# Attention heads: keys, values and block products move from the single PSUM banks to the rotation of the score pairs

**Profiler page.** One profiled execution on the slowest core, in us unless ns is written; L12 is line 12 of the kernel. 1 busy time (PEld: TensorE's weight loads), 2 busy tenths in 40 slices (PEclk: granted clock), 3 DMA queues, 4 the chain that ended last, 5 costly groups with the idle time before them and its releaser, 6 DMA issues. The chain is left out here.

```text
span 3845.0 us, 49304 instructions; the slowest of 8 cores (3833.1 to 3845.0 us)
## 1 busy us (share of the span) xinstructions
PE 3376.5 (88%) x17144; PEld 1586.9 (41%) x17144; DVE 1241.7 (32%) x2147; ACT 888.0 (23%) x1700; POOL 356.6 (9%) x643
## 2 busy tenths in 40 slices
PE   7999987777777776377769999999999999999998
PEld 3444444444444443133324444444444444444443
DVE  2335446565565655133331111110212111110114
ACT  1220016566666655200000011110000111110001
POOL 1000001111111111000000000000000000000000
PEclk9999999999999999588879999999999999999999
DMA  9112210000000000611125444444666655454444
GB/s 162 32 21 35 37 29 3 7 7 5 7 3 7 5 3 1 196 66 66 66 76 100 77 77 77 77 76 76 117 133 142 121 121 99 88 99 77 88 87 138
DMA packets 87418, 259.77 MB, mean 68 GB/s; under 512 B 9168, under 2 KB 19536, under 8 KB 85008
## 3 DMA queue, kind: packets, MB, share of 16 engines
q0 software_dynamic: 55088, 195.68, 28.7%
q1 hardware_dynamic: 28640, 48.36, 3.9%
q10 hardware_dynamic: 3456, 12.58, 1.0%
HBM read 393.01 MB, written 33.55 MB: 111 GB/s over the span
## 5 line engine op out<-in xcount | busy, mean ns | idle before, releaser
L926 PE MATMUL pF<-OX,fw 128*128 128x512 bf16 x5632 | 1217.6, 379 | 9.6 <-DMA fw<-gate_l 9.6
L926 PEld LDWEIGHTS pF<-OX,fw 128*128 128x128 bf16 x5632 | 551.4, 98 | 675.3 <-issue 12.0
L943 PE MATMUL pF<-fw,h_fm 128*128 128x512 bf16 x2656 | 573.6, 379 | 0.0
L996 DVE SCALAR_TENSOR_TENSOR h_fm<-pF,ups_sb,sil 128x512 bf16<-128x512 f32 x176 | 132.0, 751 | 1070.8 <-PE pF L926 1069.3
L943 PEld LDWEIGHTS pF<-fw,h_fm 128*128 128x128 bf16 x2656 | 259.9, 98 | 313.4
L728 PE MATMUL pOP<-ow_bf,OX 128*128 128x512 bf16 x1024 | 274.6, 437 | 109.7 <-DVE ow_bf L768 63.1
L970 ACT ACTIVATE sil<-pF,gates_sb 128x512 f32<-128x512 f32 x176 | 120.8, 687 | 1061.9 <-PE pF L926 1061.5
L583 ACT ACTIVATE E<-pD,astat 128x1024 bf16<-128x1024 f32 (+7 forms) x384 | 335.7, 874 | 81.0 <-DVE astat L631 65.2
L519 PE MATMUL pM<-Dg,E 128*128 128x128 bf16 x2176 | 215.9, 230 | 113.8 <-ACT PT L571 52.9
L502 PE MATMUL pD<-kfm,OX 128*128 128x512 bf16 (+3 forms) x640 | 225.7, 353 | 84.9 <-ACT E L583 83.7
L628 DVE TENSOR_REDUCE astat<-pD 128x1 f32<-128x1024 f32 (+7 forms) x256 | 252.8, 987 | 91.2 <-PE pD L507 88.4
(11 more groups left out here) (125 smaller groups left out, 2104.2 us busy)
## 6 DMA issues: line engine op xcount, KB each, us to landing
fw<-gate_l POOLq DMA_DIRECT2D x88, 512.0 KB, 5.5
fw<-up_l POOLq DMA_DIRECT2D x88, 512.0 KB, 5.3
fw<-down_q POOLq DMA_DIRECT2D x88, 512.0 KB, 5.2
xst<-x POOLq DMA_DIRECT2D x16, 1024.0 KB, 6.4
qbw<-qb_t POOLq DMA_DIRECT2D x24, 384.0 KB, 4.5
Qp<-xq POOLq DMA_DIRECT2D x16, 512.0 KB, 14.1
stage<-ow_l SPq DMA_DIRECT2D x32, 256.0 KB, 4.6
stg_a<-ow_l ACTq DMA_DIRECT2D x16, 512.0 KB, 4.9
```

Source lines behind the costliest of these rows:

```text
L926: mm = pe.matmul(P[b][:], ring[n % R][:, d * 128:(d + 1) * 128], OX[:, d * S + c0:d * S + c0 + HT], start=(d == 0), stop=(d == DC - 1))
L943: mm = pe.matmul(P[tc][:], h_fm[:, ii * GT + tc * 128:ii * GT + (tc + 1) * 128], ring[n % R][:, i4 * 512:(i4 + 1) * 512], start=(ii == 0), ...
```

**Timings so far.**

| what | value |
|---|---|
| median of 3 runs | 3847.76 us (3845.69 to 3850.0) |
| profiled execution: its own time | 3846.6 us |
| profiled execution: span of the slowest core | 3845.0 us |
| spans of the 8 cores | 3833.1 to 3845.0 us |
| TensorE matmul busy over the span | 3376.5 us (88%) |
| VectorE, ScalarE, GpSimd busy | 1241.7, 888.0, 356.6 us |
| 1200 to 1350 us (heads): PE, DVE, ACT busy | 113.34, 91.66, 93.84 of 150 us |
| granted TensorE clock, same stretch | 0.93 |

**Reference program.**

```python
kv = rmsnorm(ckv, kv_a_ln_w) @ kv_b_w.T          # latent 512 -> keys and values of 16 heads
kv = kv.reshape(B, S, H, NOPE + VD).transpose(0, 2, 1, 3)
k_nope, v = (kv[..., :NOPE], kv[..., NOPE:])
...
scores = jnp.einsum('bhqd,bhkd->bhqk', query, key_s) * SCALE
causal = jnp.tril(jnp.ones((S, S), bool))
scores = jnp.where(causal[None, None], scores, -jnp.inf)
probs = jax.nn.softmax(scores.astype(jnp.float32), axis=-1).astype(query.dtype)
attn = jnp.einsum('bhqk,bhkd->bhqd', probs, v)
attn = attn.transpose(0, 2, 1, 3).reshape(B, S, H * VD)
return attn @ o_w.T
...
x = _layernorm(x + _L0_attn_ref(x, ...), axis=-1)
x = _layernorm(x + _L0_ffn_ref(x, ...), axis=-1)
```

**Change tried.** Keys, values and a block's output now take a whole pair of `pD` each, in one rotation of three with the scores; keys and values come in pieces of 1024 columns, half as many. Each user of a pair waits for the copy or the exponential that frees the use three places earlier. The two `pM` banks take the transpose groups in strict turns. The order on TensorE within a slot moves: the first half of a block's product stands behind the third group of transposes and its second half is last. The slots in which keys and values are made change too.

```diff
@@ -401,14 +401,14 @@
         def keys_at(s):
 
             h, i = s // TC + 1, s % TC
-            return [(h, (i - 2) // 4)] if h < H and i % 4 == 2 else []
+            return [(h, i // 8)] if h < H and i % 8 == 4 else []
 
         def values_at(s):
 
-            first = (0, 1, 3, 4, 5, 7, 8, 9)
+            first = (0, 2, 5, 8)
             p, i = s // (2 * TC) + 1, s % (2 * TC)
             return ([(0, first.index(s))] if s in first else []) + (
-                [(p, (i - 13) // 2)] if p < H // 2 and i in range(13, 29, 2) else [])
+                [(p, (i - 14) // 4)] if p < H // 2 and i in (14, 18, 22, 26) else [])
 
         def block_at(s):
 
@@ -418,16 +418,28 @@
         SLOTS = 4 * (H * NP - 1) + 8
 
 
-        bank_of, b = {}, 0
-        for j in range(NP):
-            bank_of["k", 0, j] = j % 2
+        place, freed_by = {}, []
+
+        def takes(key, sem, count):
+            place[key] = len(freed_by)
+            freed_by.append((sem, count))
+
+        for j in range(2):
+            takes(("k", 0, j), k_out, j + 1)
         for s in range(SLOTS):
-            r = s - 3
-            units = [(r, g) for g in range(ngr[r % TC])] if 0 <= r < ROWS else []
-            units += [("k", *u) for u in keys_at(s)] + [("v", *u) for u in values_at(s)]
-            for u in units:
-                b = 1 if block_at(s) is not None else 1 - b
-                bank_of[u] = b
+            if s < ROWS:
+                takes(("s", s, 0), expd, seg0(s) + 1)
+                if nseg[s % TC] == 2:
+                    takes(("s", s, 1), expd, seg0(s) + 2)
+            if block_at(s) is not None:
+                takes(("o", block_at(s)), o_out, block_at(s) + 1)
+            for h, j in keys_at(s):
+                takes(("k", h, j), k_out, 2 * h + j + 1)
+            for p, j in values_at(s):
+                takes(("v", p, j), v_out, 4 * p + j + 1)
+
+        def pair_of(*key):
+            return pD[place[key] % 3]
 
         with nc.Block(no_gpsimd_drain=True) as blk:
             @blk.gpsimd
@@ -440,10 +452,10 @@
                     gp.tensor_scalar_mul(Dg[r % ND][:], cI[:], stat[:, c0 + 5:c0 + 6]).then_inc(diag, 1)
 
                 def load_weights(h):
-                    after(gp, kprod, NP * (h - 1))
+                    after(gp, kprod, 2 * (h - 1))
                     gp.dma_start(out=kw[h % 2][:], in_=io["kvbk_l"][h]).then_inc(kw_in[h % 2], 16)
                     if h % 2 == 0:
-                        after(gp, vprod, 8 * (h // 2 - 1))
+                        after(gp, vprod, 4 * (h // 2 - 1))
                         gp.dma_start(out=vw[(h // 2) % 2][:], in_=io["kvbv_p"][h // 2]).then_inc(vw_in[(h // 2) % 2], 16)
 
                 gp.dma_start(out=kpe[1][64:128, :], in_=kpe[0][0:64, :]).then_inc(khi_in, 16)
@@ -457,53 +469,53 @@
 
             @blk.tensor
             def _(pe):
-                freed = [None, None]
-
-                def take_bank(b):
-                    if freed[b] is not None:
-                        pe.wait_ge(*freed[b])
-                    return b
+                t_freed = []
+
+                def take_pair(*key):
+                    n = place[key]
+                    if n >= 3:
+                        pe.wait_ge(*freed_by[n - 3])
+                    return pD[n % 3]
 
                 def keys(h, j):
-                    b = take_bank(bank_of["k", h, j])
+                    pair = take_pair("k", h, j)
                     pe.wait_ge(kw_in[h % 2], 16 * (h // 2 + 1))
-                    for l in range(LATC):
-                        mm = pe.matmul(pM[b][:], kw[h % 2][:, l * 128:(l + 1) * 128],
-                                       c_fm[:, l * S + j * 512:l * S + (j + 1) * 512],
-                                       start=(l == 0), stop=(l == LATC - 1))
+                    for c in (0, 512):
+                        for l in range(LATC):
+                            mm = pe.matmul(pair[:, c:c + 512], kw[h % 2][:, l * 128:(l + 1) * 128],
+                                           c_fm[:, l * S + j * 1024 + c:l * S + j * 1024 + c + 512],
+                                           start=(l == 0), stop=(l == LATC - 1))
                     mm.then_inc(kprod, 1)
-                    freed[b] = (k_out, h * NP + j + 1)
 
                 def values(p, j):
-                    b = take_bank(bank_of["v", p, j])
+                    pair = take_pair("v", p, j)
                     pe.wait_ge(vw_in[p % 2], 16 * (p // 2 + 1))
-                    for t in (2 * j, 2 * j + 1):
+                    for i in range(4):
+                        t = 4 * j + i
                         for l in range(LATC):
-                            mm = pe.matmul(pM[b][:, (t % 2) * 256:(t % 2 + 1) * 256],
+                            mm = pe.matmul(pair[:, i * 256:(i + 1) * 256],
                                            c_fm[:, l * S + t * 128:l * S + (t + 1) * 128],
                                            vw[p % 2][:, l * 256:(l + 1) * 256],
                                            start=(l == 0), stop=(l == LATC - 1))
                     mm.then_inc(vprod, 1)
-                    freed[b] = (v_out, p * 8 + j + 1)
 
                 def scores(r, g):
                     h, qc = r // TC, r % TC
                     if r >= ROWS or g >= nseg[qc]:
                         return
-                    k, pch, i = kfm[h % 2], h % 8, seg0(r) + g
+                    k, pch, pair = kfm[h % 2], h % 8, take_pair("s", r, g)
                     if r == 8 * TC:
                         pe.wait_ge(khi_in, 16)
                         pe.wait_ge(khi_zero, 1)
-                    after(pe, expd, i - 2)
                     for c in range(g * 1024, g * 1024 + width(qc, g), 512):
                         n = min(512, (qc + 1) * 128 - c)
-                        bank = pD[i % 3][:, c - g * 1024:c - g * 1024 + n]
-                        pe.wait_ge(k_out, h * NP + c // 512 + 1)
+                        bank = pair[:, c - g * 1024:c - g * 1024 + n]
+                        pe.wait_ge(k_out, 2 * h + c // 1024 + 1)
                         pe.matmul(bank, OX[:, h * S + qc * 128:h * S + (qc + 1) * 128], k[:, c:c + n],
                                   start=True, stop=False)
                         if c + n == (qc + 1) * 128:
                             o = qc * 128 - g * 1024
-                            pe.matmul(pD[i % 3][:, o:o + 128], cI[:], cMask[:], start=False, stop=False)
+                            pe.matmul(pair[:, o:o + 128], cI[:], cMask[:], start=False, stop=False)
                         mm = pe.matmul(bank, Qp[:, pch * S + qc * 128:pch * S + (qc + 1) * 128],
                                        kpe[h // 8][:, c:c + n], start=False, stop=True)
                     mm.then_inc(score, 1)
@@ -513,13 +525,16 @@
                     if not 0 <= r < ROWS or g >= ngr[r % TC]:
                         return
                     qc = r % TC
-                    b = take_bank(bank_of[r, g])
+                    m = gr0(r) + g
+                    b = m % 2
                     pe.wait_ge(diag, r + 1)
+                    if m >= 2:
+                        pe.wait_ge(*t_freed[m - 2])
                     for kt in range(4 * g, min(4 * g + 4, qc + 1)):
                         mm = pe.matmul(pM[b][:, (kt % 4) * 128:(kt % 4 + 1) * 128], E[r % NE][:, kt * 128:(kt + 1) * 128],
                                        Dg[r % ND][:], start=True, stop=True)
                     mm.then_inc(turned, 1)
-                    freed[b] = (t_dve, dve0(r) + g // 2 + 1) if g % 2 else (t_act, act0(r) + g // 2 + 1)
+                    t_freed.append((t_dve, dve0(r) + g // 2 + 1) if g % 2 else (t_act, act0(r) + g // 2 + 1))
 
                 def apply(s, half):
                     n = block_at(s)
@@ -527,31 +542,30 @@
                         return
                     h, qb = n // NP, n % NP
                     if half == 0:
-                        take_bank(0)
+                        take_pair("o", n)
                         pe.wait_ge(t_act, act0(4 * n + 4))
                         after(pe, t_dve, dve0(4 * n + 4))
-                        pe.wait_ge(v_out, 8 * (h // 2) + 2 * qb + 2)
+                        pe.wait_ge(v_out, 4 * (h // 2) + qb + 1)
                     last = 4 * qb + 3
                     for kt in range(half * 2 * (qb + 1), (half + 1) * 2 * (qb + 1)):
                         q0 = max(0, kt - 4 * qb) * 128
                         v0 = kt * 256 + (h % 2) * 128
-                        mm = pe.matmul(pM[0][:, q0:512], vt[(h // 2) % 2][:, v0:v0 + 128],
+                        mm = pe.matmul(pair_of("o", n)[:, q0:512], vt[(h // 2) % 2][:, v0:v0 + 128],
                                        PT[n % 2][:, kt * 512 + q0:(kt + 1) * 512], start=(kt == 0), stop=(kt == last))
                     if half == 1:
                         mm.then_inc(pv, 1)
-                        freed[0] = (o_out, n + 1)
-
-                for j in range(NP):
+
+                for j in range(2):
```

(28 more changed lines are left out.)

**Outcome.** Change in run time: +4.3%.

The changed kernel took 4009.25 us (median of 4 runs, 4008.73 to 4020.26) against 3847.76 us; the ratio is 1.0426 with a 95% interval of 1.0403 to 1.045, some 160 us slower. Some executions of a kernel ran with the cores of one die or of both at a lower granted clock and took longer; every time and every comparison here is of the other executions. The profiled execution took 4020.26 us and its slowest core, core 6, spans 4018.7 us. The slices of the two pages show where the time went: the heads are longer, and TensorE, VectorE and ScalarE are all less busy in them.

A forecast was written before the change was run, and what follows sets the result against it. In the heads, about 960 us, it saw no engine full and TensorE waiting for exponentials and copies. About 125 us of new waits less 77 saved gave 3848 + 48 = 3896 us, 8 times in 10 between 3845 and 3938.

The forecast's parts named there:

- Behind a block TensorE stands 2.0 us, behind values 2.4, behind keys 1.0: Rows of two segments: next scores wait for a late exponential; per head, blocks 4.0, values 2.4, keys 1.0 us.
- The next slot's second scores, about 0.5 more each, 1.5 us a head; 125 us in all: Second scores need an exponential behind a 0.6 us transpose copy; all new waits 8.9 us a head, less about 1 hidden.
- Copy waits of 77 us go: TensorE's waits for copies out of the two single banks in the heads: some 70 to 80 us expected to go.
- The rival that late exponentials would hide behind other work, 3821 us: Late exponentials hide behind TensorE's other work, costing only 50 us against 77 saved; faster by over 0.2%: chance 0.17.

The follow-up runs named there:

- block alone in pairs: Changed kernel with keys and values back in the single banks, in the earlier pieces and slots; block's product in the pairs, new TensorE order: 3895.4 to 3903.9 us.
- keys and values in pairs: Changed kernel with only the block's product put back into a single bank; keys and values stay in the rotation: 4012.1 to 4015.8 us, ratio 1.0423.

**Why the direction was right and the size wrong.**

The forecast was 3896 us with a range of 3845 to 3938, from 125 us of new waits for exponentials less 77 us of saved waits for copies. The kernel took 4009 us: slower, as forecast, but by 160 us and not 48. The heads, from the first to the last copy of a block's product, took 163 us more.

**The main cause.** Scores wait for exponentials. TensorE's waits for them rose from 83.7 to 287.7 us in the heads, because a user of a pair of banks between two rows makes the next scores need the exponential of the row just scored. Part of that is ScalarE's order: it makes the exponential only after it has waited for, and copied, the block's product or the values. With the exponential alone moved ahead of those copies, the changed kernel took 3872.1 us in place of 4009. The waits for exponentials fell by 83 us and stayed at about 200, since the second scores of a row still wait. So this place in ScalarE's order is shown to account for about 80 of the 204 us of new waits. That the rest comes of the fuller rotation itself is read from the waits, and no run shows it alone. The Trainium skill says in "Perfetto Trace Analysis", section "Tensor Engine Instruction", that ScalarE is a strict FIFO; the trace agrees: an exponential whose maximum was ready at 1381.38 us began at 1383.34, behind a copy.

**"Behind a block TensorE stands 2.0 us, behind values 2.4, behind keys 1.0": right in size.** One stretch of the timeline shows 2.04, 2.47 and 0.93 us. Per head these waits came to 4.1, 2.3 and 0.7 us, for which the forecast had 4.0, 2.4 and 1.0.

**"The next slot's second scores, about 0.5 more each, 1.5 us a head; 125 us in all": mis-sized, the step that failed most.** All waits for exponentials grew by 204 us. The second scores stood still 1.33, 1.44 and 1.55 us: with the pair before theirs freed late, they need an exponential that waits for the next slot's scores, its transposes and their copy, one after another. Per head (heads 1 to 14, one core) their waits rose from 3.5 to 6.8 us, and those of first scores that follow no keys, values or block's product, which the forecast left out, from 1.7 to 2.9: 4.5 us a head in place of 1.5, some 48 us over 16 heads. The sum also left out that keys, values and products wait for exponentials themselves (16.5 us), and took 1 us a head, 16 us, off as hidden, of which there is no sign.

**"Copy waits of 77 us go": mis-sized.** 61 us went (118.7 to 57.8). 29.2 us of what is left is put down to block products behind copies; since a product now also has to take its pair, some of that may be the pair's exponential, which the trace does not part.

**Busy time put at nothing: left out.** TensorE was busy 17 to 20 us longer with the same products, and waited 3 us more for diagonals. With 79 us too little for exponentials and 16 too much for copies that is the miss: 79 + 16 + 17 + 3 = 115, the 163 us measured in the heads less the 48 forecast.

**What the forecast did not price: the order and the slots.** It read the diff as a change of banks. The new order on TensorE alone, with the old banks, made the kernel about 48 us slower (3896.8 us): two groups of transposes then follow each other in one bank, and TensorE's waits for ScalarE's copies of transposes rose from 52.9 to 102.4 us. With keys and values in the new slots and in double portions as well, it took 3933 to 3947 us; with them in the pairs, 4012 us; with the block's product in the pairs too, 4009 us. Taken in that order the steps are 48, about 37, about 78 and about -3 us, by medians. They interact, so the 48 us of the order need not be a part of the 160: in the changed kernel the transposes alternate between the banks, and transposes wait 27.9 us for those copies. The block's move took 84 us of copy waits from the kernel with the order alone and gave 101 us of exponential waits, for no net loss. The net loss of this sequence lies with keys and values. Another sequence of steps would share it out otherwise; the new banks with the old order on TensorE were not tried.

**A part is the clock, and its cause is open.** From the first to the last copy of a block's product (us; waits are TensorE's; one core of each profile):

```
                                   length   busy  exponentials  copies  granted clock
before                              959.0  722.4          83.7   115.8           0.94
order alone                        1010.7  736.1          83.1   151.7           0.92
block alone in pairs               1011.8  737.3         184.3    67.9           0.90
new slots and pieces, old banks    1042.9  754.4          75.1   165.9           0.90
keys and values in pairs           1122.2  789.4         150.0   136.7           0.86
after                              1122.0  742.9         282.5    57.8           0.90
after, exponential first            985.6  696.9         199.3    40.0           0.95
```

The products are the same, and so a longer busy time goes with a lower clock. Of the 137 us regained with the exponential first, 46 are busy time, 83 exponential waits and 18 copy waits, less about 11 of others. The last step to the changed kernel, the block's product into the pairs, looks free only because 46 us more of idle time came with 46 us less of busy time. The Trainium skill says in "TensorE: Matmul & The Clock Gate", section "What's actually happening", that the clock has the levels 1.2 and 2.4 GHz and depends on how busy the engine has been. The rows do not follow the share of idle time alone: it was 25% before at 0.94, 34% after at 0.90, but 29% at 0.95 with the exponential first and 30% at 0.86 with keys and values in the pairs. No run here changed the clock by itself.

**The rival that late exponentials would hide behind other work, 3821 us:** it did not happen as the engines were programmed. With the exponential first on ScalarE, so that it runs beside the product, the kernel still took 3872.1 us, 24 more than before.

**What to carry to other kernels.**

A shared rotation of buffers is as deep as its slowest user leaves it: before adding users to it, write down for each acquisition whose release it now needs, and at which place in the releasing engine's program that release stands. Put the instruction that frees what TensorE needs next ahead of any copy that has to wait for TensorE itself. The Trainium skill advises in "Perfetto Trace Analysis", section "Optimizing Tensor Performance", that independent matmul groups should rotate through different PSUM banks; here, with one rotation of three pairs shared by scores, keys, values and outputs, the measured time went from 3848 to 4009 us.

**What the runs showed that was not expected.**

Moving two lines of TensorE's order in the kernel before, with no bank, size or count changed, cost 48 us. Moving one call of ScalarE's in the changed kernel, likewise, gave 137 us back, of which about 46 came as less busy time at a higher granted clock (0.95 for 0.90) and not as shorter waits. Part of it came in rows of one segment, which the change had not slowed: 2.5 of 8.7 us a head. The kernel before may gain from that move too; it was not tried. And making a unit of keys or values in rows of one segment, where a row leaves two pairs free, still left the kernel at 3964 us: those rows grew by 5.4 us a head where the moved work is about 3.8, and about 1.1 of the other 1.6 is what the moved pieces wait for exponentials themselves.
